# Moving one half-tile copy from ScalarE to VectorE, and the bias of V into the output bias, in a windowed-attention kernel

**Profiler page.** How to read it: one execution, slowest core, us unless ns; L and a number is a source line. 1 busy time by engine, 2 the same in 40 slices (tenths; PEclk the granted TensorE clock), 3 DMA queues, 4 the chain that set the end, 5 groups by cost and what they waited for, 6 DMA issues and landing times.

```text
span 933.0 us, 43228 instructions; the slowest of 8 cores (923.3 to 933.0 us)
## 1 busy us (share of the span) xinstructions
PE 742.5 (80%) x16556; PEld 596.2 (64%) x16556; DVE 754.0 (81%) x3364; ACT 765.6 (82%) x2977; POOL 639.1 (69%) x1706
## 2 busy tenths in 40 slices
PE   0000078999899999999999999999999999998986
PEld 0000076787777777777777777777777777777764
DVE  5688847888788888888888888888888888888874
ACT  0000038999999999999999999999999999999995
POOL 5150016667677778887877787788787888887773
PEclk9999999999999999999999999999999999999999
DMA  8999914224214231423242323232333233222101
GB/s 242 313 343 324 337 32 135 69 60 138 59 46 133 48 93 46 138 48 89 51 138 49 93 51 117 70 92 49 91 92 91 50 93 94 48 51 71 26 15 47
DMA packets 44589, 97.38 MB, mean 104 GB/s; under 512 B 10208, under 2 KB 29152, under 8 KB 41312
## 3 DMA queue, kind: packets, MB, share of 16 engines
q1 hardware_dynamic: 42528, 94.47, 33.7%
q10 hardware_dynamic: 1856, 0.15, 0.1%
HBM read 52.11 MB, written 8.39 MB: 65 GB/s over the span
## 4 chain that ended last, share of the span: by engine, by line
ACT 70%; DMA 11%; PE 10%; DVE 3%; issue 3%; POOL 1%; SPq 1%; ACTq 0%; DVEq 0%; POOLq 0%
ACT probs L519 39%; ACT pt_sb L526 16%; DMA k_all<-x_image_d 10%; ACT q_all L508 5%; ACT k_all L496 5%; ACT o_parts L536 5%; PE s_bank L390 2%; PE o_bank L435 2%; PE t_bank L407 2%; PE kq_bank L340 2%; DVE q_diag L671 1%; PE y_bank L447 1%; PE v_bank L365 1%; DVE probs L724 1%; POOL probs L625 1%
## 5 line engine op out<-in xcount | busy, mean ns | idle before, releaser
L625 POOL TENSOR_SCALAR probs<-probs,inv_sum 128x144 f32<-128x144 f32 x1024 | 390.2, 397 | 176.3 <-DVE inv_sum L733 169.0
L519 ACT ACTIVATE probs<-probs,minus_max 128x144 f32<-128x144 f32 x1024 | 411.6, 407 | 17.6 <-DVE minus_max L724 15.9
L724 DVE CUSTOM_DVE_ANT_0 probs<-s_bank,bias_all 128x144 f32<-128x144 f32 x1024 | 252.8, 302 | 38.3 <-PE s_bank L390 29.5
L407 PE MATMUL t_bank<-ident,probs 128*128 128x128 f32 x1024 | 204.7, 282 | 57.5 <-ACT pt_sb L526 52.1
L526 ACT ACTIVATE pt_sb<-th_bank 64x256 f32<-64x256 f32 x512 | 191.3, 374 | 6.9 <-PE t_bank L407 2.4
L614 POOL TENSOR_TENSOR q_diag<-q_all,head_mask 128x128 f32<-128x128 f32 x512 | 188.6, 400 | 11.2 <-ACT q_all L508 11.2
L519 ACT ACTIVATION_READ_ACCUMULATOR probs<-probs,minus_max 128x1 f32 x1024 | 195.9, 191 | 0.0
L407 PEld LDWEIGHTS t_bank<-ident,probs 128*128 128x128 f32 x1024 | 116.3, 141 | 123.6 <-POOL probs L625 104.1
L390 PE MATMUL s_bank<-k_all,q_diag 64*32 64x144 f32 x8192 | 187.1, 289 | 5.8 <-DVE minus_max L724 3.8
L740 DVE COPY pt_sb<-t_bank 128x512 f32<-128x512 f32 x256 | 171.8, 671 | 1.9 <-PE t_bank L407 1.9
L733 DVE RECIPROCAL inv_sum<-row_sum 128x2 f32<-128x2 f32 x512 | 83.5, 163 | 76.6 <-ACT probs L519 68.2
(11 more groups left out here) (49 smaller groups left out, 775.1 us busy)
## 6 DMA issues: line engine op xcount, KB each, us to landing
k_all<-x_image_d SPq DMA_DIRECT2D x64, 512.0 KB, 11.2
v_all<-v_stage SPq DMA_DIRECT2D x288, 64.0 KB, 2.1
v_all<-v_all SPq DMA_DIRECT2D x98, 128.0 KB, 2.4
x_band<-x_d SPq DMA_DIRECT2D x9, 1024.0 KB, 5.5
y_strip<-x_own_d SPq DMA_DIRECT2D x8, 1024.0 KB, 5.3
out_d<-y_strip SPq DMA_DIRECT2D x7, 1024.0 KB, 4.7
v_all<-v_all SPq DMA_DIRECT2D x14, 160.0 KB, 2.7
out_d<-y_strip SPq DMA_DIRECT2D x1, 768.0 KB, 3.9
```

Of the source, the lines that this page charges most:

```text
L407: mm = nc.tensor.transpose(keys_first[:, place, r], probs[:, J % 2, pair, r, cb:cb + TILE_CB].rearrange("p c b k -> p (c b k)"), ident[:])
L519: nc.scalar.activation(w, w, ACT.Exp, bias=minus_max[:, J % 2, n:n + 1], scale=-1.0, accum_out=row_sum[:, J % 2, n:n + 1]).then_inc(exp_do ...
L625: nc.gpsimd.tensor_scalar(w, w, inv_sum[:, J % 2, n:n + 1], 1.0, ALU.mult, ALU.mult).then_inc(normed, 1)
L724: nc.vector.tensor_tensor_reduce(out=window(J % 2, i, r), in0=s_bank[r][:, WIN_KEYS * (i % 2):WIN_KEYS * (i % 2 + 1)].rearrange("p (c k) - ...
```

**Timings so far.**

| | us |
|---|---|
| time before, median of 3 runs (lowest, highest) | 934.46 (933.95, 937.08) |
| the profiled execution's own time | 934.98 |
| its span on the slowest core | 933.0 |
| ScalarE (ACT) busy | 765.6 (82%) |
| VectorE (DVE) busy | 754.0 (81%) |
| TensorE (PE) busy | 742.5 (80%) |
| GpSimd (POOL) busy | 639.1 (69%) |

**Reference program.**

```python
proj = xt @ w_in.T + b_in                      # xt: _gn(x), blocks of 16 tokens
q, k, v = ...                                  # k, v: 3x3 neighbouring blocks
scores = einsum('bhvnqd,bhvnkd->bhvnqk', q, k) * scale + amask
attn = softmax(scores, axis=-1)
out = einsum('bhvnqk,bhvnkd->bhvnqd', attn, v)
return x + (out @ w_out.T + b_out)
```

**Change tried.** The right half tile of pair 1 is copied by VectorE, behind its copy of the two full tiles, where ScalarE copied it. The bias of V is no longer added to the attention output: as the weights of each query sum to one, it is projected once (`project_bias`, at the start) and added to the output bias. With it gone, `keep_o` is one copy of 128x512 in place of two activations of 128x256, and `split_o` one subtraction of 128x512 in place of two operations of 128x256.

```diff
@@ pe
+            def project_bias():
+                pe.wait_ge(bias_ready, 1)
+                for g in range(HG):
+                    mm = nc.tensor.matmul(th_bank[:, 0:1], w_out[:, g], b_all[:, 2 * HG + g:2 * HG + g + 1],
+                                          start=g == 0, stop=g == HG - 1)
+                mm.then_inc(out_bias_made, 1)
...
+                if n == 0:
+                    project_bias()
@@ act, keep_pt_halves
-                for parts, place in ((slice(0, HALF), PT_LEFT[pair]), (slice(HALF, PARTS), PT_RIGHT[pair])):
+                sides = ((slice(0, HALF), PT_LEFT[pair]), (slice(HALF, PARTS), PT_RIGHT[pair]))
+                for parts, place in sides[:2 - pair]:
@@ act, keep_o
-                for g in range(HG):
-                    ins = nc.scalar.activation(o_parts[:, 0, g], o_bank[:, g * PAIR_TOKENS:(g + 1) * PAIR_TOKENS],
-                                               ACT.Identity, bias=b_all[:, 2 * HG + g:2 * HG + g + 1])
-                ins.then_inc(o_ready, 1)
+                nc.scalar.activation(o_parts[:, 0].rearrange("p g n -> p (g n)"), o_bank[:], ACT.Copy).then_inc(o_ready, 1)
@@ dve, keep_pt
-                nc.vector.tensor_copy(places, t_bank[:].rearrange("p (s c) -> p s c", s=2)).then_inc(pt_dve, 1)
+                ins = nc.vector.tensor_copy(places, t_bank[:].rearrange("p (s c) -> p s c", s=2))
+                if pair == 1:
+
+                    ins = nc.vector.tensor_copy(pt_sb[HALF:PARTS, pt_place(J, PT_RIGHT[pair])].rearrange("p r h q -> p (r h q)"),
+                                                th_bank[HALF:PARTS, 0:2 * PARTS])
+                ins.then_inc(pt_dve, 1)
@@ dve, split_o
-                for g in range(HG):
-                    ins = nc.vector.scalar_tensor_tensor(
-                        out=o_parts[:, 1, g], in0=o_bank[:, g * PAIR_TOKENS:(g + 1) * PAIR_TOKENS],
-                        scalar=b_all[:, 2 * HG + g:2 * HG + g + 1], in1=o_parts[:, 0, g],
-                        op0=ALU.add, op1=ALU.subtract)
-                ins.then_inc(o_split, 1)
+                nc.vector.tensor_tensor(o_parts[:, 1].rearrange("p g n -> p (g n)"), o_bank[:],
+                                        o_parts[:, 0].rearrange("p g n -> p (g n)"), ALU.subtract).then_inc(o_split, 1)
@@ dve, start
+                if n == 1:
+                    dve.wait_ge(out_bias_made, 1)
+                    nc.vector.tensor_tensor(b_out[:], b_out[:], th_bank[:, 0:1], ALU.add).then_inc(out_bias_ready, 1)
```

More of the change, by code:

```diff
@@ L154, in build @@
         mean_ready, mean_seen, bias_ready = sem("mean_ready"), sem("mean_seen"), sem("bias_ready")
+        out_bias_made, out_bias_ready = sem("out_bias_made"), sem("out_bias_ready")
         cleared_pool = sem("cleared_pool")
@@ L403, in transposes @@
                 pe.wait_ge(pt_act, at(J * 2 + pair))
+                pe.wait_ge(out_bias_ready, 1)
                 for bank, place, cb in ((t_bank, 0, 0), (th_bank, 0, TILE_CB), (t_bank, 1, 2 * TILE_CB)):
```

**Forecast.** VectorE's chain was taken to bind beside ScalarE at steps into even quads: about 0.1 us more for some 60 pairs, 6 us, less about 1.5 in the first strip, 934.5 + 4.5 = 939 us; range 922 to 950.

**Outcome.** Run time went up by 2.0%.

The kernel after the change takes 953.52 us (median of 4 runs, 953.44 to 954.46), beside 934.21 us before (933.79 to 937.08): 1.020 times as long, with an interval of 1.0183 to 1.0216. It is slower by 19.3 us.

A forecast was written before the change was run, and what follows sets the result against it.

The forecast's parts named there:

- ScalarE is not the only bound: Step into an even quad: next exponential comes no earlier than VectorE's chain allows, so ScalarE's relief would not give 40 us.
- The step into an odd quad is slack: Step into an odd quad: bias add waits for TensorE's scores, which come no sooner; ScalarE's gain there is slack.
- The price of the copy in the chain: VectorE's chain into an even quad: new copy 0.33 us, about 0.1 hidden in a wait, step grows by about 0.2.
- a shorter rounding: Rounding of x before an even quad: delay moves it partly away from what doubles it (0.70 against 0.35); credited 0.1 us.
- the way the prediction leaned: Whole kernel: slower by over 0.3%, chance 0.47; within 0.3%, chance 0.2.
- The rival way: Rounding drops to 0.35 everywhere, steps into even quads shorten by 0.15 to 0.2 us, about 924 us; faster, chance 0.33.
- The first strip: First strip, projections in every quad: ScalarE has more to shed, about 1.5 us off the sum.

**Why the prediction was right about the place and wrong about the price.**

**The main cause.** The place is the step into an even quad (a quad is 16 columns of a strip of the image; a step runs from the first exponential of one quad to that of the next). There VectorE's program decides when the next exponential begins: a reciprocal, a copy of transposed weights, the new copy, a reciprocal, a rounding of x, its split (the remainder of the rounding), and the bias add, for which the exponential waits. The change is slower because the new copy starts at partition 64, among instructions that start at partition 0. The copy and two instructions behind it then start only when the one ahead has ended, and no longer overlap with it. The same kernel with the halves exchanged, VectorE copying partitions 0 to 63 and ScalarE 64 to 127, took 930.6 us beside 933.2 before (0.997 times); as changed, the kernel took 953.5 beside 934.2 (1.020 times). Nothing else differs between the two than which engine has which half. In the chain they are 0.48 us apart: 0.33 are the three late starts, and 0.12 the rounding, which after the change begins just as GpSimd begins a scaling of the weights, and ends 0.15 us behind that scaling.

The Trainium skill has the late starts as a rule, in VectorE: DVE Perf Modes, Two Vector instructions with no wait between them: an instruction is held when an input starts in another group of 32 partitions than the last read from that memory did, or its output in another than the last write into it, and a "held instruction starts only when every earlier Vector instruction has finished". The traces agree in four places: copy behind copy 0.71 us instead of 0.61, reciprocal behind the copy 0.45 instead of 0.33, bias add behind the split 0.52 instead of 0.41, and at the step into an odd quad the residual (x and the output bias added to the projected output) behind the reciprocal 0.20 instead of 0.08. By that rule the bias add is held although three instructions stand between it and the copy, because it is the next one to read PSUM.

**ScalarE is not the only bound: right.** The prediction held that VectorE's chain ends together with ScalarE's at the step into an even quad. With the new copy left out and ScalarE's relief kept, the kernel took 931.4 us beside 936.4, where the relief of 0.6 us in 64 pairs of quads would have been nearly 40 us. The two times from which the prediction read this, ScalarE's work ending at 514.94 and the next exponential starting at 514.90, show only that ScalarE was busy until then. What shows the tie is the bias add: it started at 514.56, 0.34 us before the exponential, and after the change, where ScalarE stood idle and waited for it, the exponential followed it after the same time (0.35).

The Trainium skill says in Perfetto Trace Analysis, Identifying the Most-Contended Engine, that the engine with the highest occupancy is to be optimized first. That was ScalarE here (82% beside VectorE's 81%), and relieving it alone was worth 5 us; the measurement decides.

**The step into an odd quad is slack: right.** It took 6.23 us before and 6.22 after. Moving the copy only there gave 930.4 us beside 936.4, a gain of 6.0 us; moving it only in the steps into even quads gave 962.2, a loss of 25.8 us, with the same number of copies moved.

**The price of the copy in the chain: the step that failed.** The prediction put the new copy at "an estimated 0.33 behind another one", of which 0.1 would hide in a wait, and credited 0.1 for a shorter rounding: 0.1 us in each pair of quads. Measured: 0.49 us. From the first copy to the next reciprocal VectorE takes 1.16 us instead of 0.72, so the copy adds 0.45 where 0.2 was put; with the half that starts at partition 0 it takes 0.94, an addition of 0.22, as estimated. The delayed bias add adds another 0.11, which the prediction did not have. The first copy also starts 0.09 us later behind its reciprocal, once its transposes have ended; it does so with the new copy left out as well, so this comes with ScalarE's relief. The rounding gave back more than was credited (0.15, from 0.73 to 0.58 start to start), but with the left half it gives back 0.28.

| start to start, us (medians) | before | after | halves exchanged |
|---|---|---|---|
| reciprocal to copy | 0.08 | 0.18 | 0.18 |
| copy to next reciprocal | 0.72 | 1.16 | 0.94 |
| reciprocal to rounding | 0.11 | 0.08 | 0.07 |
| rounding to split | 0.73 | 0.58 | 0.46 |
| split to bias add | 0.41 | 0.52 | 0.41 |
| bias add to exponential | 0.34 | 0.35 | 0.34 |
| sum | 2.39 | 2.87 | 2.39 |

So with the halves exchanged the cost of the copy and the gain of the rounding cancel, and the sum is that of before. That the kernel became slower, the way the prediction leaned, is therefore in part luck: what the prediction had in its sum costs nothing here, and the loss comes from the late starts, which it did not have. The rival way that it named, a rounding that shortens and so gains, came about with the halves exchanged in part, and less in the change as made.

**The first strip: right in sign, too small.** It was put at 1.5 us and became 4.3 us shorter on the slowest cores, 2.5 by the medians of all cores.

**Open.** Moving the bias alone, with ScalarE copying all half tiles, gained nothing (1.0023 times, 1.0002 to 1.0044), although ScalarE has 0.24 us less to do in each pair of quads. Its ordinary steps are those of before. Six steps into even quads were 0.65 to 2.9 us longer; in five of them TensorE paused for 0.5 to 2.1 us within its scores, and the profile does not show why.

**What to carry to other kernels.**

When an instruction is moved to VectorE, look at the partition that it starts at as well as its size: among instructions that start at partition 0, a copy that starts at 64 cost 0.45 us in place of 0.22, and delayed the next instruction that reads PSUM by 0.11; give VectorE the half that starts where its neighbours start. A chain of waits that stands on one engine does not tell how close the next chain is, and neither does an engine that is busy without a break. Compare the time from the other engine's result to the work it feeds with what that takes when it is waited for: 0.34 us from bias add to exponential where ScalarE was busy throughout, and 0.35 where it waited, so VectorE had no time to spare. In an in-order program, price moved work at each place where it will stand: the same copy was free in one step and cost 0.49 us in the next.

**What the runs showed of the hardware that was not expected.**

The hold at a change of the start partition reaches past the neighbouring instruction: the bias add, with three instructions between it and the copy, started 0.52 us behind the split in place of 0.41, as the first to read PSUM since.

ScalarE has such a price too. Its copies take 0.36 to 0.38 us from either half, but what stands behind them starts sooner behind a left half tile than behind a right one. Here the bias of the queries follows a left half tile (the change as made) and, behind the dots, a right one (halves exchanged):

```profile
525.93 0.36 ACT L539 ACTIVATE pt_sb<-th_bank 64x256 f32<-64x256 f32 x1
526.20 0.82 ACT L520 ACTIVATE q_all<-kq_bank,b_all 128x256 f32<-128x256 f32 x2
...
516.92 0.38 ACT L539 ACTIVATE pt_sb<-th_bank 64x256 f32<-64x256 f32 x1
517.33 0.84 ACT L520 ACTIVATE q_all<-kq_bank,b_all 128x256 f32<-128x256 f32 x2
```

From start to start this was 0.26 us behind the left half and 0.40 behind the right one, each both the median and the least of 68 cases. Even so the kernel with the halves exchanged took no longer than the one before the change.

VectorE's rounding from SBUF to SBUF took from 0.35 to 0.70 us for the same 128x256. In 148 of 150 roundings it ended 0.14 to 0.16 us behind the end of a GpSimd instruction beside it, so its length goes by where in that instruction it begins: delaying it can shorten it (0.70 to 0.42 with the halves exchanged), or less so, where it meets the beginning of the next one (0.55 in the change as made).
